# Spreading the B rows of a state-space scan with float32 one-hot matmuls in place of three bf16 parts

### What does this kernel compute?

```python
x_dbl = jnp.einsum('hod,blhd->blho', xw, xh)
dt_r, Bm, Cm = jnp.split(x_dbl, [H_DT, H_DT + H_DS], axis=-1)     # 16, 16, 16 rows a head
delta = softplus(einsum('hdr,blhr->blhd', dtw, dt_r) + dt_b)
def step(s, inp):
    d_t, u_t, B_t, C_t = inp
    dA = jnp.exp(d_t[..., None] * A)
    s = s * dA + (d_t * u_t)[..., None] * B_t[:, :, None, :]
    y_t = jnp.einsum('bhdn,bhn->bhd', s, C_t)
    return (s, y_t)
```

### Which lines change?

The projection's copy `xds` becomes double-buffered float32 and is read by the one-hot matmuls directly, over its first 16 partitions; the one-hot weights become float32 of 16 rows. The bf16 copy on ScalarE, the three subtractions on GpSimd, their semaphores and the two extra copies of the weight columns go away. With two buffers of `xds`, its copy waits for the delta matmul and the store of C of one unit earlier.

```diff
-            sel = sb("sel", [P, NS, P], BF16)
+            sel = sb("sel", [NS, NS, P], F32)
...
-                    for at in (0, MID, LOW):
-                        sp.dma_start(xp_w[:, :, at:at + 2 * NS], xp_wT[:, :, DTR:]).then_inc(s_par, 16)
+                    sp.dma_start(xp_w[:, :, 0:2 * NS], xp_wT[:, :, DTR:]).then_inc(s_par, 16)
...
-            xds = sb("xds", [P, L], F32)
-            bc3 = sb("bc3", [P, 2, L], BF16)
-            bcr = sb("bcr", [P, L], F32)
+            xds = sb("xds", [P, 2, L], F32)
...
                         if g == 0:
-                            wait(pe, s_split, (q + 1) * 3)
+                            wait(pe, s_xds, q + 1)
                         wait(pe, s_scan, p - 1)
                         for i in range(2):
-                            mm = pe.matmul(psB[:, g % 2, i, :], sel[:, 2 * g + i, :], bc3[:, h % 2, :],
+                            mm = pe.matmul(psB[:, g % 2, i, :], sel[:, 2 * g + i, :], xds[0:NS, h % 2, :],
                                            start=True, stop=True)
...
                         wait(act, s_B, (v - 1) * NP)
-                        act.activation(bc3[:, h % 2, :], psG[:, 0, :], ACT.Copy).then_inc(s_cast, 1)
-                        wait(act, s_split, v * 3)
-                        wait(act, s_dtp, v)
-                        wait(act, d_crow, 16 * v)
-                        act.activation(xds[:], psG[:, 0, :], ACT.Copy).then_inc(s_xds, 1)
+                        wait(act, s_dtp, v - 1)
+                        wait(act, d_crow, 16 * (v - 1))
+                        act.activation(xds[:, h % 2, :], psG[:, 0, :], ACT.Copy).then_inc(s_xds, 1)
...
-                                if g in (0, 1, 2) and prep:
-                                    wait(pool, s_prod, q * NP + g + 1)
-                                    split(v, vh, g)
```

More of the change, by code:

```diff
@@ L133, in _ @@
                     sp.wait_ge(s_zero, 1)
-                    for at in (0, MID, LOW):
-                        sp.dma_start(xp_w[:, :, at:at + 2 * NS], xp_wT[:, :, DTR:]).then_inc(s_par, 16)
+                    sp.dma_start(xp_w[:, :, 0:2 * NS], xp_wT[:, :, DTR:]).then_inc(s_par, 16)
                     sp.dma_start(xp_w[:, :, DT0:DT0 + DTR], xp_wT[:, :, 0:DTR]).then_inc(s_par, 16)
                     sp.dma_start(xa[:], of_batch(x_v, 0)).then_inc(d_xa, 16)
-                    sp.wait_ge(s_par, 16 * 7)
+                    sp.wait_ge(s_par, 16 * 5)
                     sp.wait_ge(s_small, 16 * len(small))
@@ L148, in _ @@
                                        pattern=[[-1, P]], channel_multiplier=1).then_inc(s_const, 1)
[L150 to L153, removed]
+                    pool.affine_select(out=sel[:], in_=sel[:], compare_op=ALU.not_equal, fill=1.0, base=0,
+                                       pattern=[[-1, NS], [0, P]], channel_multiplier=1).then_inc(s_const, 1)
+                    pool.wait_ge(s_const, 4)
                 @block.scalar
@@ L254, in build @@
             s_xd = sem("s_xd")
-            s_cast = sem("s_cast")
             s_xds = sem("s_xds")
-            s_split = sem("s_split")
             s_dtp = sem("s_dtp")
@@ L337, in store_C @@
                         wait(sp, s_xds, v + 1)
-                        sp.dma_start(c_d[h % 2], xds[NS:2 * NS, :]).then_inc(d_crow, 16)
+                        sp.dma_start(c_d[h % 2], xds[NS:2 * NS, h % 2, :]).then_inc(d_crow, 16)
                     def spread_C(v, h, half):
@@ L390, in dt_mm @@
                         wait(pe, s_xds, v + 1)
-                        pe.matmul(psG[:, 1, :], dt_w[DT0:DT0 + DTR, h * P:(h + 1) * P], xds[DT0:DT0 + DTR, :],
+                        pe.matmul(psG[:, 1, :], dt_w[DT0:DT0 + DTR, h * P:(h + 1) * P], xds[DT0:DT0 + DTR, h % 2, :],
                                   start=True, stop=True).then_inc(s_dtp, 1)
@@ L756, in _ @@
                         pool.memset(rsc[:, k, :], v).then_inc(s_rsc, 1)
[L758 to L768, removed]
                     def put_delta(v, h, k):
@@ L832, in _ @@
                     for k in range(3):
-                        split(0, 0, k)
-                    for k in range(3):
                         put_delta(0, 0, k)
```

### Where does the old version spend its time?

The page is one execution under the profiler, slowest core; times in us unless marked ns, Lnnn a source line. Parts: engine busy times, 40 slices in busy tenths (PEclk is TensorE's granted clock), DMA queues, the critical chain, the costliest instruction groups (busy, mean ns, idle before and its releaser), DMA issues. The chain is left out here.

```text
span 1795.6 us, 27034 instructions
## 1 busy us (share of the span) xinstructions
PE 1357.9 (76%) x8030; PEld 1057.0 (59%) x8030; DVE 1452.1 (81%) x1845; ACT 760.8 (42%) x1258; POOL 1159.5 (65%) x841
## 2 busy tenths in 40 slices
PE   4677776777777777767877776865538999799996
PEld 2354454554455454544545454544438999799996
DVE  2599999899898989989888998999278655865566
ACT  2455555445454454454454454452024223422232
POOL 3498787777877877786886877768237233623334
PEclk8889899888898888889888898887559999899998
DMA  2333423433242342434324233433153114311141
GB/s 90 119 130 143 153 118 118 163 122 118 124 159 112 133 156 94 159 112 152 138 99 142 118 141 112 160 118 129 43 191 126 41 47 136 119 41 50 56 135 26
DMA packets 56711, 208.31 MB, mean 116 GB/s; under 512 B 9511, under 2 KB 33575, under 8 KB 48320
## 3 DMA queue, kind: packets, MB, share of 16 engines
q1 hardware_dynamic: 49408, 187.07, 28.3%
q0 software_dynamic: 7232, 20.46, 4.1%
HBM read 189.65 MB, written 18.91 MB: 116 GB/s over the span
## 5 line engine op out<-in xcount | busy, mean ns | idle before, releaser
L790 POOL TENSOR_TENSOR sc<-st,cbc 128x1024 f32<-128x1024 f32 x256 | 620.7, 2427 | 242.2 <-DVE st L949 176.6
L949 DVE TENSOR_TENSOR_SCAN st<-dA,psB 128x512 f32<-128x512 f32 x512 | 597.0, 1208 | 31.3 <-DVE psB L943 12.0
L449 PE MATMUL psB<-bc,sel 128*128 128x512 bf16 x512 | 172.7, 423 | 290.0 <-DVE st L949 289.6
L457 PE MATMUL psY<-ident,sc 128*128 128x128 f32 x2048 | 322.5, 310 | 41.1 <-POOL sc L790 41.1
L457 PEld LDWEIGHTS psY<-ident,sc 128*128 128x128 f32 x2048 | 285.8, 162 | 109.6 <-POOL sc L790 54.6
L671 ACT ACTIVATE dA<-delta,a_neg 128x512 f32<-128x512 f32 x512 | 334.1, 713 | 29.0 <-POOL delta L782 22.8
L943 DVE TENSOR_TENSOR psB<-psB,du 128x1024 f32<-128x1024 f32 x256 | 310.7, 1214 | 16.1 <-PE psB L449 7.4
L449 PEld LDWEIGHTS psB<-bc,sel 128*128 128x128 bf16 x512 | 36.8, 100 | 432.3 <-DVE st L949 359.1
L1313 PE MATMUL ps<-g1h,w2h 128*128 128x256 f32 x640 | 181.7, 284 | 0.0
L1315 PE MATMUL ps<-g1h,w2l 128*128 128x256 f32 x640 | 180.0, 281 | 0.0
L1314 PE MATMUL ps<-g1l,w2h 128*128 128x256 f32 x640 | 180.0, 281 | 0.0
(11 more groups left out here) (183 smaller groups left out, 2708.0 us busy)
## 6 DMA issues: line engine op xcount, KB each, us to landing
cbc<-c_rows SPq DMA_DIRECT2D x64, 2048.0 KB, 7.2
stage<-in_w SPq DMA_DIRECT2D x30, 512.0 KB, 7.3
stage<-in_w SPq DMA_DIRECT2D x6, 1024.0 KB, 5.6
xa<-in_x_in SPq DMA_DIRECT2D x8, 512.0 KB, 9.2
xr<-in_x_in SPq DMA_DIRECT2D x8, 512.0 KB, 7.4
mbc<-mod_rows SPq DMA_DIRECT2D x8, 512.0 KB, 8.3
x_gb_rows<-x2b SPq DMA_DIRECT2D x8, 512.0 KB, 9.3
x_gb_rows<-mbc SPq DMA_DIRECT2D x8, 512.0 KB, 10.3
```

The source lines that it names most:

```text
L449: mm = pe.matmul(psB[:, g % 2, i, :], sel[:, 2 * g + i, :], bc3[:, h % 2, :], start=True, stop=True)
L457: mm = pe.matmul(psY[:, h % 2, t * P:(t + 1) * P], src[:, t * P:(t + 1) * P], ident[:], is_transpose=True, start=first and t == 0, stop=la ...
L790: pool.tensor_tensor(sc[:, g % RP], st[:, g % RS], cbc[:, g // (NP // 2), 2 * g % NP:2 * g % NP + 2, :], ALU.mult).then_inc(s_prod, 1)
L949: last = dve.tensor_tensor_scan(out=st[:, g % RS, i, :], data0=dA[:, g % RA, i, :], data1=psB[:, g % 2, i, :], initial=0.0, op0=ALU.mult, ...
```

### What were the times without the change?

| what | before |
|---|---|
| median of 3 runs | 1798.55 us (1797.58 to 1798.72) |
| profiled execution, its own time | 1797.33 us |
| its span | 1795.6 us |
| VectorE (DVE) busy | 1452.1 us, 81% |
| TensorE (PE) busy | 1357.9 us, 76% |
| GpSimd (POOL) busy | 1159.5 us, 65% |
| ScalarE (ACT) busy | 760.8 us, 42% |
| mean granted TensorE clock | 0.874 |

### Faster or slower?

New time over old: 1.0323, so slower.

| what | before | after |
|---|---|---|
| median of 4 runs | 1798.07 us (1796.87 to 1798.72) | 1870.38 us (1848.17 to 1885.22) |
| ratio, 95% interval | 1 | 1.0323 (1.0248 to 1.0397) |
| profiled execution, its span | 1795.6 us | 1862.0 us |
| TensorE (PE) busy | 1357.9 us, 76% | 1715.7 us, 92% |
| VectorE (DVE) busy | 1452.1 us, 81% | 1391.8 us, 75% |

The change is slower. The ratio leaves out the two slowest executions of the changed kernel, so it is smaller than the ratio of the medians, 1.040. The four executions of the kernel before agree within 0.1%; the changed one scatters over 2%, and its time follows the clock: 1848, 1864, 1877 and 1885 us at a mean granted clock of 0.904, 0.896, 0.892 and 0.888.

A forecast was written before the change was run, and what follows sets the result against it. VectorE bounded the scan stage at 38.1 us a unit; longer TensorE spreads would stall it, making a unit about 41 us. That is 2.9 us more, times 32 units, 92 us: 1890 us, range 1820 to 1985.

The forecast's parts named there:

- VectorE bounds the stage, and TensorE will: Scan stage: VectorE, 34.7 of 38.1 us a unit, bounds before; after, TensorE's 4.6 to 5.2 us pairs stall it.
- 2.9 us more a unit, 92 us: Scan stage: a unit grows to about 41 us through longer float32 spreads and VectorE stalls, over 32 units.
- 10.2 us of passes: TensorE, spread: float32 takes a pair from 0.43 to 1.71 us at full clock, 10.2 us more a unit.
- 8.7 us of waits: TensorE, scan stage before the change: 8.7 us a unit waiting for a scan to free the spread's buffer.
- the stalls behind guest work: Pairs 1 to 5: TensorE needs 4.6 to 5.2 us against 3.55 us of product and scans, so VectorE stalls.
- the way to no loss: Scan stage: full clock, passes fill only waits, VectorE stays bound, near 1795 us; chances 0.06 faster, 0.06 within 0.2%.
- A 16-row matmul is no cheaper: TensorE: the delta projection's 16-row matmul took 1.12 us, against 0.86 us priced for a float32 spread matmul.
- TensorE with no gaps should be granted a higher clock: TensorE, scan stage: without gaps, a clock above 0.85 to 0.87 wins back some of the added 10.2 us.
- GpSimd mostly waits for scans, so the split buys little: GpSimd, scan stage: removing three subtractions, with one ScalarE copy, a unit gains little; no figure given.
- The softplus waits lengthen: Scan stage: the delta projection comes later, lengthening the 28.0 us of waits for the softplus; no size given.
- The base of the sum, 38.1 us a unit: Scan stage before the change: 21 units in the 800 us from 300 to 1100 us, about 38.1 us each.

### Why the time was in the range, and which steps of the prediction failed

The forecast was 1890 us, between 1820 and 1985; the kernel took 1870.4 us, against 1798.1 before. The side and the bound that was named are right. The sum's errors went in opposite directions: a gain of 53 us from the split was left out, the 92 us put on the passes and the stalls behind them were 25, and 101 us that the 16-row form costs were not seen. That the total came within 20 us is luck.

The main cause of the slowdown is the form of the new spread, float32 matmuls over only 16 rows: with the same matmuls over all 128 rows the kernel took 1769.4 us. The 16-row spread makes TensorE the bound of the scan stage, where it is busy 97% of 300 to 1100 us after 74% before, and then the stage loses time where the granted clock falls. Of the 71.5 us by which the stage grew, 64.6 lie in the 16 of its 32 units (one batch and head each) that had a granted clock of 0.92 or less. The parts, in medians:

| part | us | from |
|---|---|---|
| split and its waits left out | -53 | bf16 spread without the split: 1744.8 against 1797.5 |
| float32 passes, over 128 rows | +25 | float32 spread over 128 rows, no split: 1769.4 |
| two changes of rows a pair | +42 | four columns over 16 rows instead of 128: 1820.5 against 1778.4 |
| the rest of the 16-row form | +59 | 1870.4 - 1769.4 - 42 (44 with the mean of the two shortest executions, 1855.9) |

- "VectorE bounds the stage, and TensorE will" was right. VectorE's busy share fell from 91% to 84%, TensorE's waits for scans from 181.9 to 24.4 us in 800 us, and VectorE came to wait for the spread, 69.3 us over the scan stage after 7.4 before. Starting the second state's rows at partition 64, so that a pair's two matmuls run side by side, brought the kernel to 1767.0 us.
- "2.9 us more a unit, 92 us", from passes that outgrow TensorE's waits, failed. The passes were priced rightly, 0.43 us each, but with all 128 rows in use they cost 25 us: most of them fit into TensorE's waits. The forecast's 10.2 us of passes less 8.7 us of waits give 1.5 of its 2.9 us; the stalls behind guest work (the next units' projections and convolution) and for the softplus, which were to make up the rest, were given no figure. That the passes just fill the waits was the way to no loss that the prediction gave, and they nearly took it.
- "A 16-row matmul is no cheaper" was too mild: it is dearer. The prediction read it from the duration of the 16-row delta projection, 1.12 us, which could not show that; the starts of the instructions around a 16-row matmul do. From the start of a spread to the start of the sums behind it were 1.91 us, for 1.72 us of passes. The page "TensorEngine Tiling (Array Packing)" of the Trainium skill (Tiling Modes, Key Properties) says that changing the tiling mode drains TensorE. The runs fit this: with two changes between 128 and 16 rows a pair the kernel took 42 us longer than without, 0.16 us for each of 256 pairs.
- "TensorE with no gaps should be granted a higher clock" was half right. In 300 to 1100 us it rose from 0.85 to 0.87 up to 0.92 to 0.94, but over the whole scan stage only from 0.86 to 0.89, and in the last four units it fell from 0.81 to 0.74. The runs with 128 rows had 0.98 to 1.00. The changed kernel and the one that sends only four columns of each pair over 16 rows both kept TensorE busy for 97% of 300 to 1100 us, at a clock of 0.93 and 1.00; they differ in the rows that most columns stream through. A low clock costs little where TensorE is not the bound: with the second state's rows at partition 64 it was 0.86 over the scan stage, TensorE was busy 89% of 300 to 1100 us, and the kernel took 1767.0 us. No run isolates the share of the clock in the 59 us, but two units of the changed kernel with the same instructions took 38.4 us at a clock of 1.00 and 44.4 us at 0.88. The share varies: from the fastest to the slowest of the four executions the rest is 37 to 74 us.
- "GpSimd mostly waits for scans, so the split buys little" failed: with the split left out of the kernel before, it took 53 us less. GpSimd was in fact busy for 78% of 300 to 1100 us, and its idle time was no measure of what its work costs. Its subtractions held up VectorE, whose last softplus step took 1585 ns with the split and 722 without, 1.6 us of VectorE a unit in all. The page "SBUF — State Buffer" of the Trainium skill (Who interferes with whom) says that a VectorE instruction with two inputs in SBUF contends with a GpSimd instruction that reads SBUF; the trace agrees, 1.53 us for the step when a subtraction was already running, 0.69 us in the changed kernel.
- "The softplus waits lengthen" held over the scan stage, where they went from 29.9 to 44.1 us, 0.4 us a unit; in 300 to 1100 us alone they went from 28.0 to 22.4.
- The base of the sum, 38.1 us a unit, belongs to 300 to 1100 us and not to the whole stage, whose units took 37.2 us before and 39.4 after: 2.2 us more a unit, where 2.9 was forecast. Those 800 us show little of the loss; 43 of the 71.5 us fell in the first four and the last four units.

### What carries over to other kernels?

A one-hot or other short matmul between full ones is worth padding to the rows of its neighbours: here, with zero weights over all 128 partitions the same float32 spread took 1769 instead of 1870 us. Price a matmul by the start of what follows it, not by its own duration. Before calling an engine's work free because it has idle time, look at what the bounding engine's instructions last while that work runs. Read a stage from its first to its last unit before trusting a stretch in its middle.

### What did the runs show of the hardware that was not expected?

Two 16-row matmuls at different partitions run at the same time, as here the delta projection at partition 32 and the spread at partition 0 in the changed kernel:

```profile
1017.61 0.69 PE L385 MATMUL psG<-xds,dt_w 16*128 16x512 f32 x1
1017.61 0.69 PE L443 MATMUL psB<-xds,sel 16*128 16x512 f32 x1
```

In the changed kernel the granted clock falls to 1.2 GHz with no gap on TensorE ahead of it. The timeline and three windows (PE busy is the first sum, PEclk the third number from the end) around one such fall:

```profile
803.69 1.98 PE L443 MATMUL psB<-xds,sel 16*128 16x512 f32 x4
805.60 1.75 PE L451 MATMUL psY<-ident,sc 128*128 128x128 f32 x8
807.28 3.78 PE L443 MATMUL psB<-xds,sel 16*128 16x512 f32 x4
```

```profile
804.00:806.00 2.00, 2.00 (x7) 0.78 (x6) 1.88 (x3) 2.00 (x5) 2.00 (x2) 0.97 0.00 0
806.00:808.00 2.00, 2.00 (x8) 1.44 (x7) 1.87 (x3) 0.56 (x1) 2.00 (x2) 0.50 0.00 0
...
828.00:830.00 2.00, 2.00 (x4) 0.67 (x2) 2.00 (x3) 0.00 (x0) 0.00 (x0) 0.56 0.00 0
```

It stays at half for some 23 us, with TensorE busy throughout, and a spread then takes 3.78 us. The page "TensorE: Matmul & The Clock Gate" of the Trainium skill (Part 1) says that the clock is gated by how busy TensorE has been lately; by the busy time of these records alone the fall would not be expected, so here the measurement decides. The time of the changed kernel scattered over 2% with its clock. Where only four columns of a pair went over 16 rows, with TensorE as busy and the clock at 1.00, four executions lay within 0.2%.
